# Reordering the stages of the wide attention's software pipeline

### Which function is being tuned?

```
q = rmsnorm((x @ Wq).reshape(B, Sq, 16, 128), gq)      # 16 heads of 128
k = rmsnorm((ctx @ Wk).reshape(B, Skv, 16, 128), gk)
v = (ctx @ Wv).reshape(B, Skv, 16, 128)
attn = softmax(einsum('bqhd,bkhd->bhqk', q, k) / sqrt(128))
out = einsum('bhqk,bkhd->bqhd', attn, v).reshape(B, Sq, 2048) @ Wo
```

### What does the change do?

Four lists are put in another order, one per engine. On TensorE `scores` moves from behind `turn_queries` to behind `turn_keys`, so that `turn_probs` and `output` come right behind `turn_queries` and `scores` and `mix` adjoin at the end of a body. On VectorE and ScalarE the softmax's stages and the splitting of the mix move to the head of the body with a lag one larger, on GpSimd the scaling of the probabilities does the same. `scores` keeps its lag of 5; what reads it is now in the next body. No instruction is added or taken away.

```diff
@@ -1475,8 +1475,8 @@
                         mm = pe.transpose(t_ps[:, k * P:(k + 1) * P], xn[:, k * P:(k + 1) * P], ident[:])
                     mm.then_inc(xnt_made, 1)
 
-                pipeline(pe, UNITS, PER, [(3, project), (2, turn_x), (4, turn_queries), (5, scores), (6, turn_probs),
-                                          (4, turn_keys), (7, output), (6, mix)], 1)
+                pipeline(pe, UNITS, PER, [(3, project), (2, turn_x), (4, turn_queries), (6, turn_probs), (7, output),
+                                          (4, turn_keys), (5, scores), (6, mix)], 1)
 
             @block.scalar
             def _(act):
@@ -1522,8 +1522,8 @@
 
                 act.wait_ge(gain_made, 1)
                 act.wait_ge(made, 1)
-                pipeline(act, UNITS, PER, [(3, square), (2, x_high), (4, copy_queries), (6, copy_probs),
-                                           (4, copy_keys), (6, y_high), (5, exps)], 1)
+                pipeline(act, UNITS, PER, [(7, y_high), (6, exps), (3, square), (2, x_high), (4, copy_queries),
+                                           (6, copy_probs), (4, copy_keys)], 1)
 
             @block.vector
             def _(dve):
@@ -1608,9 +1608,9 @@
 
                 dve.scalar_tensor_tensor(out=gains[:, 2:3], in0=gains[:, 0:1], scalar=SCALE,
                                          in1=gains[:, 1:2], op0=ALU.mult, op1=ALU.mult).then_inc(gain_made, 1)
-                pipeline(dve, UNITS, PER, [(3, sum_squares(QUERY)), (2, x_low), (3, sum_squares(KEY)),
-                                           (3, normalise(QUERY)), (5, maxima), (3, normalise(KEY)), (5, shift),
-                                           (1, layer_norm_apply), (0, layer_norm), (6, y_low), (5, sum_probs),
+                pipeline(dve, UNITS, PER, [(6, maxima), (6, shift), (7, y_low), (6, sum_probs), (3, sum_squares(QUERY)),
+                                           (2, x_low), (3, sum_squares(KEY)), (3, normalise(QUERY)),
+                                           (3, normalise(KEY)), (1, layer_norm_apply), (0, layer_norm),
                                            (7, add_residual)], 1)
 
             @block.gpsimd
@@ -1651,7 +1651,7 @@
                                        ALU.subtract).then_inc(cts_lo, 1)
 
                 pool.memset(squares[:], EPS).then_inc(made, 1)
-                pipeline(pool, UNITS, PER, [(3, root), (1, split_ctx), (0, layer_norm_root), (5, scale_probs)], 1)
+                pipeline(pool, UNITS, PER, [(6, scale_probs), (3, root), (1, split_ctx), (0, layer_norm_root)], 1)
 
 
 def ffn_ternary(nc, x_in, x_out, ternary, w1, w2, ident, minus_half):
```

### What does the profiler show before the change?

How to read it: one execution, slowest core, us unless ns; L and a number is a source line. 1 busy time by engine, 2 the same in 40 slices (tenths; PEclk the granted TensorE clock), 3 DMA queues, 4 the chain that set the end, 5 groups by cost and what they waited for, 6 DMA issues and landing times. The chain is left out here.

```text
span 1033.5 us, 21332 instructions
## 1 busy us (share of the span) xinstructions
PE 912.5 (88%) x6476; PEld 745.4 (72%) x6476; DVE 706.8 (68%) x1553; ACT 520.9 (50%) x1088; POOL 514.1 (50%) x750
## 2 busy tenths in 40 slices
PE   2799898639999999994899999999999999967997
PEld 1567676527777877773688888888888888755886
DVE  4778888426668687763677777777777777625884
ACT  3576776313434434331555555555555555513664
POOL 4789888213536454343444444444444444304664
PEclk9999999658999999997899999999999999957999
DMA  4411100054001010101000000000000000001221
GB/s 144 165 37 38 53 29 29 16 179 207 1 21 42 21 41 0 42 1 59 1 19 25 23 23 23 23 23 23 23 23 23 23 23 25 7 6 42 76 76 51
DMA packets 41650, 44.00 MB, mean 43 GB/s; under 512 B 4712, under 2 KB 39020, under 8 KB 40832
## 3 DMA queue, kind: packets, MB, share of 16 engines
q1 hardware_dynamic: 41600, 43.39, 12.9%
HBM read 34.99 MB, written 8.39 MB: 42 GB/s over the span
## 5 line engine op out<-in xcount | busy, mean ns | idle before, releaser
L1628 POOL TENSOR_TENSOR w_rnorm<-w_ssq,minus_half 128x4 f32<-128x4 f32 x128 | 127.5, 1007 | 43.3 <-DVE w_ssq L1545 41.7
L1621 POOL TENSOR_TENSOR w_pn<-w_probs,w_rsums 128x256 f32<-128x256 f32 x64 | 39.2, 613 | 160.2 <-DVE w_rsums L1553 160.2
L1409 PE MATMUL w_q_ps<-w_weights,w_xnt 128*128 128x512 f32 x384 | 109.2, 420 | 3.6 <-DVE w_qn L1561 2.6
L1464 PE MATMUL w_o_ps<-w_weights,e_weights 128*128 128x256 f32 x768 | 110.0, 294 | 1.4 <-DVE e_weights L1569 1.4
L1545 DVE TENSOR_REDUCE w_ssq<-w_squares 128x4 f32<-128x516 f32 x128 | 84.3, 686 | 30.4 <-ACT w_squares L1492 28.7
L1464 PEld LDWEIGHTS w_o_ps<-w_weights,e_weights 128*128 128x128 f32 x768 | 98.3, 195 | 1.7 <-DVE e_weights L1569 1.7
L1155 POOL TENSOR_TENSOR e_gated<-e_gated,e_spread 128x512 f32<-128x512 f32 x44 | 56.8, 1291 | 68.9 <-ACT e_spread L953 67.3
L1513 ACT CAST e_weights<-w_y_ps 128x512 fp32r<-128x512 f32 x64 | 37.6, 587 | 97.6 <-PE w_y_ps L1453 97.6
L1409 PEld LDWEIGHTS w_q_ps<-w_weights,w_xnt 128*128 128x128 f32 x384 | 68.6, 192 | 24.4 <-DVE w_qn L1561 3.6
L884 PE MATMUL e_o_ps<-e_weights,e_acts 128*128 128x256 f32 x528 | 74.4, 290 | 4.0 <-DVE e_acts L1022 4.0
L884 PEld LDWEIGHTS e_o_ps<-e_weights,e_acts 128*128 128x128 f32 x528 | 66.0, 190 | 13.2 <-issue 8.1
(11 more groups left out here) (209 smaller groups left out, 2218.8 us busy)
## 6 DMA issues: line engine op xcount, KB each, us to landing
e_weights_raw<-in_e_w_dram SPq DMA_DIRECT2D x1, 2816.0 KB, 10.3
n_xt<-in_x_dram SPq DMA_DIRECT2D x16, 128.0 KB, 2.2
n_xres<-in_x_dram SPq DMA_DIRECT2D x16, 128.0 KB, 2.1
x_scratch<-n_xres SPq DMA_DIRECT2D x16, 128.0 KB, 1.7
e_xn<-x_scratch SPq DMA_DIRECT2D x4, 512.0 KB, 3.9
w_weights_raw<-in_w_wo_dram SPq DMA_DIRECT2D x1, 2048.0 KB, 13.1
e_xres<-x_scratch SPq DMA_DIRECT2D x4, 512.0 KB, 3.9
w_weights_raw<-in_w_wq_dram SPq DMA_DIRECT2D x1, 2048.0 KB, 9.4
```

What stands on the lines that cost most here:

```text
L1409: mm = pe.matmul(q_ps[:], xnt[:, a, k, :], wq[:, b, k, cols], start=(a + b + k == 0), stop=(b == 1 and k == DK - 1))
L1464: mm = pe.matmul(o_ps[:, 0:DIM], y[:, a, h, :], w.product(b, q * QUAD + h), start=(q + h + a + b == 0), stop=(q == NQ - 1 and h == QUAD - ...
L1621: pool.tensor_tensor(pn[:, u.m % 2], probs[:], rsums[:, :, None].to_broadcast([P, QUAD, SEQ]), ALU.mult).then_inc(pn_made, 1)
L1628: pool.tensor_tensor(rnorm[:, i, :], ssq[:, i, :], minus_half[:].to_broadcast([P, QUAD]), ALU.pow).then_inc(rnorm_made, 1)
```

### What were the times without the change?

| what | value |
|---|---|
| median of three runs | 1026.78 us |
| profiled execution, its time / its span | 1035.65 / 1033.5 us |
| wide attention, 560 to 880 us: TensorE busy in each 40 us | 39.6 to 39.9 us |
| VectorE / ScalarE / GpSimd there, of 40 us | 30 to 31 / 22 to 24 / 17 to 19 us |
| granted TensorE clock there | 1.00 of full speed |
| VectorE maxima, shift, y_low, sum, reciprocal (L1533, L1538, L1569, L1550, L1553), mean | 414, 414, 692, 409, 178 ns |
| ScalarE exponentials (L1486), GpSimd probabilities (L1621), mean | 422, 613 ns |
| VectorE layer norm statistics and aggregate (L1576, L1580), once per tile, mean | 417, 182 ns |

### Faster or slower?

The edit cost 1.8% of the run time.

The changed kernel takes 1047.29 us (median of four runs, 1043.06 to 1051.13) against 1028.18 us of the kernel before in the same comparison: a ratio of 1.0183, 95% interval 1.0131 to 1.0235. It is slower by 19 us, with 13.5 to 24 us inside the interval.

The account below looks back on a forecast made before the run. TensorE was taken to bound the stage; per tile, 2.13 us of waits less 0.23 already present and 0.8 of saved switches gave +1.1 us, +18 us over 16 tiles: 1045 us, range 1028 to 1061.

Parts of the forecast that it names:

- TensorE bounds the stage: In the changed stage, from 560 to 880 us, TensorE is busy over 99% of the time, so any wait is paid in full.
- Fewer switches of the array's shape: On TensorE, scores beside mixing leave three borders per unit instead of four, saving 0.15 to 0.25 us, about 0.8 per tile.
- The wait in a quiet unit: At the probabilities' transposes, TensorE wants its input at 668.81 us and gets it at 669.08, waiting 0.27 us.
- The wait in the unit that turns x: The probabilities' transposes would idle 1.05 us behind VectorE's low half of x, against 0.23 us today.
- The wait behind the layer norm: In one unit of four, maxima behind key normalisation and 0.6 us of layer norm make probabilities about 0.54 us late.
- The sum: Per tile, 2.13 us of waits less today's 0.23 and 0.8 of saved switches: +1.1 us, times 16 tiles +18 us.
- one way to a gain: Borders of scores and mixing save 0.3 us a unit or more, probabilities keep ahead except with x: about 1019 us.

### Why the time came out as predicted, and which step missed

The forecast was 1045 us within 1028 to 1061; the kernel takes 1047 us. The main cause of the loss is that the probabilities' transposes now stand right behind the query transposes, ahead of the moment at which softmax has its result. TensorE asks for them 0.36 us after it starts the query transposes; GpSimd ends them 0.52 us after that start in a quiet unit and 1.23 us after it behind the layer norm. Turning them 1.5 us later, behind the output product, and keeping all the rest of the change, took the kernel from 1047 to 1011.4 us, 1.3% under the kernel before; and with TensorE's list as before and all other lists as after it took 1029.5 us, a ratio of 1.0029 whose interval, 0.9996 to 1.0061, includes 1.

Point by point (a quiet unit is one that neither turns x nor follows a step of the layer norm; a query group is the time from the first query transpose to TensorE's next group, 0.36 us when nothing holds it up and a full-array group follows):

- TensorE bounds the stage: right. It was busy 39.6 of 40 us before, 37 to 38.6 after, and all the time in the kernel with late probabilities.
- Fewer switches of the array's shape, forecast as one of four and 0.15 to 0.25 us a unit, 0.8 us a tile of four units: this term was too small, and its count was off. A body without x and without waits takes 6.07 us against 6.34 before, 0.27 us a unit. By rows, from each group's start to the next: four query transposes 0.36 us instead of 0.53 once scores no longer follow, two probability transposes 0.22 instead of 0.37 once scores no longer precede, output 1.51 instead of 1.60 once mixing no longer follows, key transposes 0.53 instead of 0.39 as scores now follow. Three borders with the full array go and one comes; the forecast counted the new border between scores and mixing as a full one too, and it costs nothing visible, so that two borders are saved and not one. The Trainium skill, TensorEngine Tiling (Array Packing), section Key Properties, says that changing the tiling mode drains TensorE. The traces agree with it at these borders with the full array, at 0.09 to 0.17 us each; that the time is a drain they don't show. At the border between scores and mixing nothing is seen: scores take 0.61 us up to the mixing and took 0.62 up to the transposes, mixing takes 0.65 in both.
- The wait in a quiet unit, 0.27 us: right in size (0.58 - 0.36 = 0.22 us). Its parts were off a little: GpSimd's result reaches TensorE in 0.06 us and not 0.15, and bare query transposes take 0.36 us and not 0.40.
- The wait in the unit that turns x, 1.05 us: right. The query transposes last 1.35 to 1.45 us there instead of 0.36. The cause is the shared bank, into which x of a later tile and the probabilities are both turned: with x turned into the unused half of the scores' bank they last 0.44 us. The Trainium skill, PSUM — Partial Sum Buffer, section PSUM bank collisions raise a hardware error, says to guard PSUM with semaphores by bank and quadrant, not by address; by that, columns of their own in the shared bank would not free x and the probabilities from waiting for each other. No run here tries it.
- The wait behind the layer norm, about 0.54 us: the place was right, the size too small in every other tile. It is 0.93 us in one tile (1.29 - 0.36) and 0.58 in the next (0.94 - 0.36). Where it is 0.93, the maxima start 0.78 us behind the key normalisation (forecast 0.6) and the probabilities end 2.85 us after that (forecast 2.72). With the layer norm moved ahead of the query normalisation the wait falls to 0.2 to 0.3 us.
- A wait that was left out: one quiet unit of eight waits 0.55 us (0.91 - 0.36) and not 0.27.
- The sum, +1.1 us a tile, 18 us: right for a tile, with errors that offset each other. In the twelve middle tiles (9th to 57th projection) the kernel before takes 308.8 us, the changed one 321.9, which is 1.09 us a tile more, and the one with late probabilities, whose TensorE shows no wait there, 294.4. Against this last one the changed kernel pays 2.3 us a tile, where 2.13 us of waits were forecast, and the kernel before pays 1.2, where 0.8 for the switches and 0.23 for the wait that it already had make 1.03. Both sides were too small by nearly as much; that they cancel is luck. The whole stage grew by less than 16 such tiles, by 14.9 us (402.3 to 417.2), as its first eight and its last seven bodies grew by only 0.9 and 0.8 us. The medians differ by 19 us, with an interval that reaches down to 13.5; the other 4 us are not traced to anything. What lies outside the stage varies by 12.5 us between the profiles taken (619.8 to 632.3 us), whose mean granted clocks lie between 0.944 and 0.959.
- The forecast named one way to a gain, 1019 us: 0.3 us a unit saved at the borders, and probabilities that come just in time except where x is turned. The first half nearly came true (0.27 us); the second did not, as they came 0.16 us after they were asked for in a quiet unit (0.52 - 0.36) and 0.87 us behind the layer norm (1.23 - 0.36).

Nor do the waits add up as independent terms, as the forecast had them. They form a loop: the projection feeds the squares, the sums, GpSimd's roots and the key normalisation; only behind that does VectorE take the maxima; their softmax gives the probabilities; and these now hold TensorE's next output product, scores and projection. Taking away x's wait alone gave 8.8 us of the stage, and not the 14.0 us by which the query groups of the x units shrank, as VectorE, which had caught up during that stall, was then late one unit further on. Moving the split of the mix behind the softmax's sum gave 2.5 us of the stage, as the low half ran in a gap in which VectorE waited for the exponentials.

### What carries over to other kernels?

When a stage of a software pipeline moves earlier in the list of the engine that sets the pace, compare the new moment at which it asks with the moment at which its input is made, body by body, with every rare step (a layer norm every fourth unit, a shared bank) that stands in front of the producer. Grouping matmuls of one array shape was worth 0.09 to 0.17 us here for each border with the full array, but the filler between them has to be work whose inputs are old: here the output product between query transposes and probabilities turns a loss of 1.8% into a gain of 1.3%.

### What was not expected of the hardware?

A wait can be invisible in the idle column: in quiet units TensorE's row shows none, while it takes 0.58 us from the query transposes to the next group instead of 0.36. And between two small shapes (128x64 and 64x128) no border cost is to be seen, where each border with 128x128 that was moved costs 0.09 to 0.17 us. Why one unit in eight, the length of the unrolled loop, starts its transposes 0.23 us after GpSimd's end (676.20 to 676.43 in the changed kernel) instead of 0.06 us stays open: the weight load in front of them has 0.54 us idle there that the trace puts down to `issue`, to nothing that it shows, and no run tries it.
